# A two-layer gated cross-attention kernel: one K piece stored once, V stores on another queue, context loads ahead of the stores

## Chip, cores and metric

The kernel runs on one core of a Trainium2 chip. Its time is the device time of one execution, in microseconds (us); a comparison takes the median of several executions. Five queues of instructions work side by side and meet at semaphores: TensorE (PE in the rows), VectorE (DVE), ScalarE (ACT), GpSimd (POOL) and SyncE (SP), which here does nothing but issue DMAs.

## What is computed

Two layers of cross-attention with a gated feed-forward part, for 8 batches of 512 tokens of width 512. The change touches what lies between two parts of it: the second layer's window attention needs keys and values of the context `ctx_1024`, and the first layer's second part needs a choice of tokens (a routing iteration of 50 steps, then the best 256 of 512).

```python
# the choice of tokens (layer 0), once for the queries (256) and once for keys and values (512)
def body(ab, _):
    a, bb = ab
    a = EPS * (logk - jax.nn.logsumexp((s + bb) / EPS, axis=-1, keepdims=True))
    bb = -jax.nn.relu(s + a)
    return ((a, bb), None)
(a, bb), _ = jax.lax.scan(body, (zeros, -s), None, length=50)
scores = jnp.exp((s + a + bb) / EPS)
sel_scores, sel_idx = jax.lax.top_k(scores, num_tokens)
...
# the context projections (layer 1): key = value = ctx_1024, 16 heads of 32
k = split(jnp.einsum('btc,oc->bto', key, wk) + bk)
v = split(jnp.einsum('btc,oc->bto', value, wv) + bv)
```

## The kernel before

The program is a row of six phases, one after another, with a barrier of all engines between two of them (`program`): token attention, local attention, **the phase of context projections and token choice** (`phase_route`), heavy attention, window attention (`phase_window`) and the feed-forward part. An operand that needs more than 16 bits of precision is split into a high and a low f16 piece, and a product is three matmuls.

In `phase_route` two jobs share the engines. DVE iterates the choice of tokens: seven windows of seven steps (lines 1180 to 1198), and 32 rounds of `max`, `max_index`, `match_replace` (lines 1211 to 1216). ACT takes part in every window with an exponential and a logarithm. Beside it the projections of the eight batches run, with all buffers doubled:

- SP loads the context of batch b, 1 MB, into `CX` (line 1009).
- ACT scales it (line 1084) and copies it to f16 (line 1088): `split(b)`. POOL forms the low piece (line 1035), and counts `clow`.
- PE waits for `clow` and multiplies: four K jobs (48 matmuls, line 1065), four V jobs (48 matmuls, line 1067). Six PSUM banks hold the results.
- ACT takes a K job out twice, as f32 and f16 (lines 1096 and 1099, `keys`), POOL forms its low piece (line 1038, `klow`); ACT takes a V job out (line 1106, `values`).
- SP stores K and V to DRAM (`stored`, lines 987 to 994): three stores of 512 KB for K, since the high piece is stored twice, and one of 1 MB for V.

Three orders written out by hand matter here. ACT's list of pieces is K of batch b, then `split(b + 1)`, then V of batch b; during the windows it takes three pieces each (`piece`, line 1111 and below). SP's list is: the loads of weights and constants, contexts 0 and 1, then for each batch from 1 on the stores of the batch before it, and then the next context load, which waits for `clow`; the 4 MB of weights for the next phase are issued behind context 3 (`load_ahead`). PE's list is all eight batches, and then twelve small transposes of the choice (lines 1072 to 1076), after which DVE copies the result out (line 1224) and SP stores it (lines 1016 to 1018).

`phase_window` reads K back into 96 partitions, high, low and high piece, with one DMA per batch (line 1928), and V with another (line 1930).

Of the kernel before, what the change touches and what calls it, by code (L numbers as in the profile page):

```python
# [7 lines left out]
f16 = mybir.dt.float16  # L8
# [5 lines left out]
B, S, D = 8, 512, 512  # L14
P = 128
TT = S // P
# [15 lines left out]
SEED = 140  # L32
# [904 lines left out]
def phase_route(nc, used, a, s_route, sel, qsel, qidx, ks, vs, stat, ahead):  # L937
# [14 lines left out]
    with ExitStack() as ctx:  # L952
# [33 lines left out]
        with nc.Block() as block:  # L986
            def stored(sp, b):
                u = b % 2
                sp.wait_ge(sem["klow"], SEED + 4 * b + 4)
                for c, piece in enumerate((0, 1, 0)):  # L990
                    dst = ks[b, DH * c:DH * c + DH, :, :].rearrange("d (j v) n -> v d j n", v=4)
                    sp.dma_start(dst, KH[:, u, piece, :, :]).then_inc(sem[f"kout{u}"], 16)
                sp.wait_ge(sem["vdone"], SEED + 4 * b + 4)
                sp.dma_start(vs[b, :, :], VX[:, u, :, :].rearrange("p t n -> p (t n)")).then_inc(sem[f"vout{u}"], 16)

            @block.sync
            def _(sp):
                sp.dma_start(WKV[:, 0, :], a["xwkT"].rearrange("p c n -> p (c n)")).then_inc(sem["weights"], 16)
                sp.dma_start(WKV[:, 1, :], a["xwvT"].rearrange("p c n -> p (c n)")).then_inc(sem["weights"], 16)
                sp.dma_start(BKC[:, :], a["xbk"]).then_inc(sem["weights"], 16)  # L1000
                sp.dma_start(IDF[:, :], a["idf"]).then_inc(sem["const"], 16)
                sp.dma_start(LK[:, :], a["router_k"]).then_inc(sem["const"], 16)
                sp.dma_start(BASE[:, :], a["batch_base"]).then_inc(sem["const"], 16)
                sp.dma_start(SA[:, :, :, :].rearrange("p b r t -> p b (r t)"), s_route.rearrange("b p n -> p b n")).then_inc(sem["loaded"], 16)
# [12 lines left out]
                sp.dma_start(qsel, QSEL[:, :, :]).then_inc(sem["stored"], 16)  # L1017
                sp.dma_start(qidx, QIDX[:, :, :]).then_inc(sem["stored"], 16)
                sp.wait_ge(sem["stored"], SEED + 48)
                loaded_ahead(sp, ahead, sem)  # L1020
                for u in range(2):
                    sp.wait_ge(sem[f"kout{u}"], SEED + 48 * (B // 2))
                    sp.wait_ge(sem[f"vout{u}"], SEED + 16 * (B // 2))
# [17 lines left out]
            def _(pe):  # L1041
# [6 lines left out]
                for b in range(B):  # L1048
                    u = b % 2
                    pe.wait_ge(sem["clow"], SEED + b + 1)  # L1050
# [18 lines left out]
                pe.wait_ge(sem["rows"], SEED + 1)  # L1069
                pe.wait_ge(sem["copied"], SEED + 2)  # L1070
                for t in range(TT):
                    pe.transpose(ps[1][:, 24 * t:24 * t + R2], OUTW[:, P * t:P * t + P], IDF[0:R2, 0:R2])
                    pe.transpose(ps[1][:, 24 * t + R2:24 * t + 24], OUTN[:, P * t:P * t + P], IDF[0:B, 0:B])
                for t in range(QT2):
                    pe.transpose(ps[1][:, 128 + B * t:128 + B * t + B], QW[:, P * t:P * t + P], IDF[0:B, 0:B])
                    last = pe.transpose(ps[1][:, 192 + B * t:192 + B * t + B], IF[:, P * t:P * t + P], IDF[0:B, 0:B])
                last.then_inc(sem["turned2"], 1)

            @block.scalar
            def _(act):  # L1080
# [9 lines left out]
                def keys(b, j):  # L1090
# [6 lines left out]
                    if j == 0 and b >= 2:  # L1097
                        act.wait_ge(sem[f"kout{u}"], SEED + 48 * (b // 2))
# [711 lines left out]
def phase_window(nc, used, a, x2, x3, own, ahead, room, ks, vs, stat):  # L1810
# [14 lines left out]
    with ExitStack() as ctx:  # L1825
# [67 lines left out]
        with nc.Block() as block:  # L1893
            @block.sync
            def _(sp):
# [5 lines left out]
                def body(n, b, u):  # L1901
# [293 lines left out]
            def _(pe):  # L2195
# [44 lines left out]
                def body(n, b, u):  # L2240
# [6 lines left out]
                    for p in range(PAIRS):  # L2247
# [21 lines left out]
                        if held(n, 0):  # L2269
                            t, hp = divmod(p, HP)  # L2270
                            w = P * tiles(t)
                            if p == 0:
                                pe.wait_ge(sem[f"kv{u}"], (b - u) * 16 + (SEED + 32))
# [523 lines left out]
def program(nc, a, out, x1, x1l, xr, s_route, sel, qsel, qidx, x2, x3):  # L2797
# [8 lines left out]
    with ExitStack() as ctx:  # L2806
# [3 lines left out]
        ks = nc.dram_tensor("s_ks", (B, 96, 16, S), f16).ap()  # L2810
# [102 lines left out]
```

## Time and profile before

| | us |
|---|---|
| median of 3 runs | 3503.09 |
| lowest and highest run | 3494.69, 3511.93 |
| the profiled execution, its own time | 3493.53 |
| its span, first to last instruction | 3491.90 |
| PE busy in the span | 2852.5 (82%) |
| DVE busy | 1798.5 (52%) |
| ACT busy | 1277.1 (37%) |
| POOL busy | 637.8 (18%) |
| SP's first DMA of the changed phase, of the next phase | at 1202.08, at 1478.15 |
| PE busy between these two | 180.22 of 276.20 |

The phases do not overlap, so the phase in question can be read alone: all that shortens the stretch between 1202 and 1478 shortens the program. Shares over the whole span say little of it. In the profile's rows "idle before" is the time that an engine stood still ahead of an instruction, and the arrow behind it names what ended that. A DMA's row on SP's queue lasts as long as its issue, and "to landing" is counted from there to the arrival of its data.

### The profile page before, as it was taken

The page shows a single profiled execution, that of the slowest core. Times are in us where ns is not written, and L with a number is a line of the kernel's source. Part 1 is how long each engine was busy: PE and PEld are TensorE (multiplying, and loading weights), DVE is VectorE, ACT ScalarE, POOL GpSimd, SP SyncE. Part 2 cuts the span into 40 slices and gives each one's busy share as a digit, 9 for nine tenths or more (in the row PEclk, how much of TensorE's full clock was granted, in tenths as well). Part 3 has the DMA queues.
Part 4 walks back from the last instruction along what each step waited for, and adds up shares of the span by engine and source line. Part 5 has one row for each costly group of instructions (what it writes and reads, how often), then busy time and mean ns, then how long its engine had stood idle before and what let it go on. Part 6 is the DMA issues. An engine that isn't in the chain of part 4 may idle for free. (4 is left out here: it accounts for less than half of the span.)

```text
span 3491.9 us, 74541 instructions
## 1 busy us (share of the span) xinstructions
PE 2852.5 (82%) x28460; PEld 1556.0 (45%) x28460; DVE 1798.5 (52%) x4069; ACT 1277.1 (37%) x2906; POOL 637.8 (18%) x392
## 2 busy tenths in 40 slices
PE   4777744999999668659999995598989847999998
PEld 2444422555555423225445452255656533444443
DVE  5777656555553287053333332566666546454443
ACT  3555532333343354323333332244454423222221
POOL 4454530000010033110111102111111121001000
PEclk9899877999999879779999997699999978999999
DMA  4424221111110215311212112433333230111111
GB/s 148 122 73 108 73 44 61 51 51 63 50 63 26 75 60 190 122 72 49 91 62 67 55 49 81 125 104 99 88 101 104 75 99 25 37 49 60 36 36 37
DMA packets 127458, 260.06 MB, mean 74 GB/s; under 512 B 15233, under 2 KB 57345, under 8 KB 118097
## 3 DMA queue, kind: packets, MB, share of 16 engines
q1 hardware_dynamic: 121120, 234.68, 21.4%
q0 software_dynamic: 6016, 20.98, 2.6%
q8 instruction: 216, 3.54, 0.4%
q14 instruction: 106, 0.86, 0.1%
HBM read 167.18 MB, written 75.60 MB: 70 GB/s over the span
## 5 line engine op out<-in xcount | busy, mean ns | idle before, releaser
L2180 DVE CUSTOM_DVE_ANT_0 c_junk<-c_pa,c_maskf 128x384 bf16<-128x384 f32 (+2 forms) x512 | 217.8, 455 | 218.6 <-PE c_pa L2280 213.1
L2026 ACT ACTIVATE c_px<-c_pb,c_ue 128x768 f32<-128x768 f32 (+2 forms) x256 | 189.7, 741 | 278.8 <-PE c_pb L2264 278.0
L2750 PE MATMUL d_ps<-d_xs,d_wfs 128*128 128x512 f16 x1024 | 247.3, 385 | 10.9 <-DVE d_bfs L2627 5.1
L2764 PE MATMUL d_ps<-d_wps,d_hs 128*128 128x512 f16 x1024 | 246.9, 381 | 2.8 <-DVE second_room L2702 1.7
L2528 ACT ACTIVATE d_hf<-d_ps,d_bfc,d_fsc 128x512 f32<-128x512 f32 x128 | 99.4, 777 | 398.9 <-PE d_ps L2751 398.9
L236 ACT ACTIVATE a_pr<-a_ps,a_nm 128x128 f32<-128x128 f32 x512 | 182.0, 373 | 155.6 <-DVE a_nm L290 132.9
L2681 DVE TENSOR_SCALAR d_hs<-d_hf,d_hsc 128x512 f16<-128x512 f32 x128 | 66.4, 519 | 290.7 <-ACT d_hf L2528 289.9
L778 DVE TENSOR_REDUCE b_mx<-b_pa 128x2 f32<-128x384 f32 x128 | 71.3, 557 | 236.1 <-PE b_pa L866 236.0
L829 PE MATMUL b_pw<-b_xs,b_ws 128*128 128x512 f16 x768 | 181.4, 387 | 10.9 <-DVE b_qs L755 7.6
L2260 PE MATMUL c_pb<-c_qs,c_ks 98*128 98x128 f16 x1152 | 132.3, 222 | 49.1 <-ACT c_px L2026 38.2
L1625 DVE TENSOR_REDUCE h_mx<-h_pa 128x2 f32<-128x1024 f32 x64 | 78.4, 1224 | 181.2 <-PE h_pa L1724 181.2
L2750 PEld LDWEIGHTS d_ps<-d_xs,d_wfs 128*128 128x128 f16 x1024 | 101.2, 99 | 137.1 <-issue 13.1
L2764 PEld LDWEIGHTS d_ps<-d_wps,d_hs 128*128 128x128 f16 x1024 | 98.2, 98 | 125.4 <-DVE second_room L2702 15.8
L287 DVE TENSOR_REDUCE a_mx<-a_ps 128x4 f32<-128x512 f32 x128 | 88.0, 688 | 122.4 <-PE a_ps L351 110.8
L351 PE MATMUL a_ps<-a_kh,a_qo 128*128 128x512 f32 x256 | 145.8, 654 | 0.0
L1065 PE MATMUL r_pc<-r_cs,r_wkvs 128*128 128x512 f16 x384 | 95.8, 415 | 60.5 <-POOL r_cs L1035 60.5
L2280 PE MATMUL c_pa<-c_ks,c_qs 96*128 96x384 f16 (+2 forms) x512 | 114.9, 293 | 31.6 <-DMA c_qs<-c_qhl 18.8
L584 ACT ACTIVATE b_px<-b_pb,b_ue 128x512 f32<-128x512 f32 x128 | 88.0, 688 | 129.1 <-PE b_pb L903 125.4
L1446 ACT ACTIVATE h_px<-h_pb,h_ue 128x512 f32<-128x512 f32 x128 | 88.0, 687 | 99.9 <-PE h_pb L1741 98.7
L2260 PEld LDWEIGHTS c_pb<-c_qs,c_ks 98*128 98x128 f16 x1152 | 78.3, 98 | 101.9 <-ACT c_px L2026 64.5
L1983 POOL TENSOR_TENSOR c_ots<-room,c_ots 128x512 f16<-128x512 f32 x32 | 39.5, 1235 | 445.1 <-ACT c_ots L2061 445.1
L829 PEld LDWEIGHTS b_pw<-b_xs,b_ws 128*128 128x128 f16 x768 | 73.3, 100 | 96.4 <-issue 9.2
(483 smaller groups left out, 6630.3 us busy)
## 6 DMA issues: line engine op xcount, KB each, us to landing
room<-s_x SPq DMA_DIRECT2D x25, 1024.0 KB, 6.0
second_room<-s_x SPq DMA_DIRECT2D x16, 1024.0 KB, 5.8
s_ks<-r_kh SPq DMA_DIRECT2D x24, 512.0 KB
c_ks<-s_ks SPq DMA_DIRECT2D x8, 1536.0 KB, 9.5
c_qs<-c_qhl SPq DMA_DIRECT2D x192, 64.0 KB, 2.1
a_xc<-in_x_th SPq DMA_DIRECT2D x9, 1024.0 KB, 4.8
room<-s_xr SPq DMA_DIRECT2D x9, 1024.0 KB, 9.4
d_x<-s_x SPq DMA_DIRECT2D x9, 1024.0 KB, 5.4
```

The lines of the kernel that those rows point to most:

```text
L236: last = act.activation(PR[:, r % 3, g, :], pS[r % 3][:, P * g:P * g + P], ACT.Exp, bias=NM[:, r % 4, g:g + 1], scale=SCALE, accum_out=SM[ ...
L287: dve.reduce_max(MX[:, :], pS[r % 3][:, :].rearrange("p (g n) -> p g n", n=P), axis=AX.X).then_inc(sem["step"], 1)
L351: pe.matmul(pS[r % 3][:, :], QO[:, r % 4, 0:P], KH[:, u, r, :], start=False, stop=True).then_inc(sem["scores"], 1)
L829: last = pe.matmul(w[:, :], WS[:, one, c, o:o + P], XS[:, s, two, c, :], start=first, stop=final)
L1065: last = pe.matmul(w[:, :], WKVS[:, 0, one, o:o + P], CS[:, u, two, S * c:S * c + S], start=first, stop=final)
L2026: act.activation(PX[:, r % 4, :, 0:w], pB[:, :, 0:w], ACT.Exp, scale=UE[:, 0:1]).then_inc(sem["exp"], 1)
L2180: dve.tensor_tensor_reduce(out=JUNK[:, (2 * p + e) % 4, 0:w].unsqueeze(1), in0=pA[e][:, 0:w].unsqueeze(1), in1=MASKF[:, 3 * P - w:].unsque ...
L2260: last = pe.matmul(out, KS[0:98, v, h, P * kt:P * kt + P], QS[0:98, v, h, P * t:P * t + P], start=k == 0, stop=False, skip_group_check=True)
L2280: pe.matmul(pA[e][:, 0:w], QS[0:96, u, h, P * t:P * t + P], KS[0:96, u, h, P * (t + 1) - w:P * (t + 1)], start=True, stop=True).then_inc(s ...
L2528: act.activation(HF[:, f % 2, :], pW[ring.bank["f", f]][:, :], ACT.Gelu, bias=BFC[:, f:f + 1], scale=FSC[:, 0:1]).then_inc(sem["hempty"], 1)
L2750: pe.matmul(w[:, :], WFS[:, c, P * f:P * f + P], XS[:, u, v, c, :], start=c + v == 0, stop=False)
L2764: pe.matmul(pO[t][:, :], HS[:, v, g % NH, P * t:P * t + P], WPS[:, g, :], start=g + v == 0, stop=False, skip_group_check=True)
```

## The change

Five edits in `phase_route`, the first of which reaches into `phase_window`:

1. `stored` writes the high K piece once, so a batch has two K stores; `s_ks` has 64 rows a batch where it had 96. `phase_window` loads the 64 rows, and the first 32 of them once more into partitions 64 to 95, so it issues two DMAs for K where it issued one.
2. The V store leaves `stored`; ACT issues it behind the last V job of a batch, after a wait for its own `vdone`.
3. SP issues the context load of batch b ahead of the stores of batch b - 2; the next phase's 4 MB of weights are issued right behind contexts 0 and 1.
4. At the head of SP's list the routing scores and constants come ahead of the projection weights.
5. PE's twelve transposes go ahead of the last batch, and SP's stores of the choice ahead of the last K stores.

```diff
             def stored(sp, b):
                 u = b % 2
                 sp.wait_ge(sem["klow"], SEED + 4 * b + 4)
-                for c, piece in enumerate((0, 1, 0)):
+                for c, piece in enumerate((0, 1)):
                     dst = ks[b, DH * c:DH * c + DH, :, :].rearrange("d (j v) n -> v d j n", v=4)
                     sp.dma_start(dst, KH[:, u, piece, :, :]).then_inc(sem[f"kout{u}"], 16)
-                sp.wait_ge(sem["vdone"], SEED + 4 * b + 4)
-                sp.dma_start(vs[b, :, :], VX[:, u, :, :].rearrange("p t n -> p (t n)")).then_inc(sem[f"vout{u}"], 16)
...
-                for b in range(B):
-                    u = b % 2
-                    if b >= 2:
-                        sp.wait_ge(sem["clow"], SEED + b - 1)
-                    sp.dma_start(CX[:, u, :], a["ctxT"][b, :, :, :].rearrange("p c n -> p (c n)")).then_inc(sem[f"c{u}"], 16)
-                    if b == 3:
-                        load_ahead(sp, ahead, sem)
-                    if b >= 1:
-                        stored(sp, b - 1)
-                stored(sp, B - 1)
+                context(0)
+                context(1)
+                load_ahead(sp, ahead, sem)
+                for b in range(2, B):
+                    sp.wait_ge(sem["clow"], SEED + b - 1)
+                    context(b)
+                    stored(sp, b - 2)
+                stored(sp, B - 2)
                 sp.wait_ge(sem["out"], SEED + 1)
...
+                stored(sp, B - 1)
                 sp.wait_ge(sem["stored"], SEED + 48)
...
+                    if t == TT - 1:
+                        act.wait_ge(sem["vdone"], SEED + 4 * b + 4)
+                        act.dma_start(vs[b, :, :], VX[:, u, :, :].rearrange("p t n -> p (t n)")).then_inc(sem[f"vout{u}"], 16)
...
-                        sp.dma_start(KS[0:96, 1 - u, :, :].rearrange("p h s -> p (h s)"),
-                                     ks[bass.ds(b + 1, 1), :, :, :].rearrange("o p h s -> (o p) (h s)")).then_inc(s, 16)
+                        for at, rows in ((0, 64), (64, 32)):
+                            sp.dma_start(KS[at:at + rows, 1 - u, :, :].rearrange("p h s -> p (h s)"),
+                                         ks[bass.ds(b + 1, 1), 0:rows, :, :].rearrange("o p h s -> (o p) (h s)")).then_inc(s, 16)
```

The order of the instructions at three places follows. The first is SP's list early in the phase, before and then after; `r_cx` is the context buffer, `s_ks` and `s_vs` the stored K and V, `second_room` the place of the next phase's weights.

```order
L1009 DMA r_cx<-in_ctxT 128x2048 x2
L992 DMA s_ks<-r_kh 4x128x512 x3
L994 DMA s_vs<-r_vx 128x2048
L1009 DMA r_cx<-in_ctxT 128x2048
L992 DMA s_ks<-r_kh 4x128x512 x3
L994 DMA s_vs<-r_vx 128x2048
L1009 DMA r_cx<-in_ctxT 128x2048
L90 DMA second_room<-in_hwqT 128x2048
```

```order
L1005 DMA r_cx<-in_ctxT 128x2048 x2
L90 DMA second_room<-in_hwqT 128x2048
L90 DMA second_room<-in_hwkT 128x2048
L90 DMA second_room<-in_hwvT 128x2048
L90 DMA second_room<-in_hwoT 128x2048
L1005 DMA r_cx<-in_ctxT 128x2048
L992 DMA s_ks<-r_kh 4x128x512 x2
L1005 DMA r_cx<-in_ctxT 128x2048
L992 DMA s_ks<-r_kh 4x128x512 x2
```

Context 2 moved from behind the stores of batch 0 to ahead of them, and the same holds for every later one; the V stores are gone from this list.

The second is ACT's list around the V jobs of batch 2, before and then after; `r_kw` and `r_kh` are K taken out as f32 and f16.

```order
L1084 ACTIVATE r_cx<-r_cx,r_invs 128x2048
L1088 CAST r_cs<-r_cx 128x2048
L1106 ACTIVATE r_vx<-r_pc,r_unv 128x512 x4
L1096 ACTIVATE r_kw<-r_pc,r_bks,r_unk 128x512
L1099 ACTIVATE r_kh<-r_pc,r_bks,r_unk 128x512
```

```order
L1086 ACTIVATE r_cx<-r_cx,r_invs 128x2048
L1090 CAST r_cs<-r_cx 128x2048
L1108 ACTIVATE r_vx<-r_pc,r_unv 128x512 x4
L1111 DMA s_vs<-r_vx 128x2048
L1098 ACTIVATE r_kw<-r_pc,r_bks,r_unk 128x512
L1101 ACTIVATE r_kh<-r_pc,r_bks,r_unk 128x512
```

The V store now stands between the last V job of a batch and the first K job of the next.

The third is the end of PE's list in the phase, before and then after; the jobs with `r_pc` are the projections, those with `r_ps` the transposes.

```order
L1065 MATMUL r_pc<-r_cs,r_wkvs 128x512 x48
L1067 MATMUL r_pc<-r_wkvs,r_cs 128x512 x48
L1072 MATMUL r_ps<-r_idf,r_outw 128x16
L1073 MATMUL r_ps<-r_idf,r_outn 128x8
L1072 MATMUL r_ps<-r_idf,r_outw 128x16
L1073 MATMUL r_ps<-r_idf,r_outn 128x8
```

```order
L1059 MATMUL r_ps<-r_idf,r_if 128x8
L1058 MATMUL r_ps<-r_idf,r_qw 128x8
L1059 MATMUL r_ps<-r_idf,r_if 128x8
L1076 MATMUL r_pc<-r_cs,r_wkvs 128x512 x48
L1078 MATMUL r_pc<-r_wkvs,r_cs 128x512 x48
```

The twelve transposes moved from behind the last batch's matmuls to ahead of them.

## Rows read from the trace of the kernel before

**Rows 1.** Waits, 1202 to 1520: who waited for whom, total us, times, longest.
```profile
PE r_pc L1065 <- POOL r_cs L1035: 60.5, 6, 27.7
ACT r_cx L1084 <- DMA r_cx<-in_ctxT: 24.0, 3, 10.1
```

**Rows 2.** Timeline of PE: start, length, line, operation, [idle before]; K jobs, first transpose.
```profile
1299.36 12.69 PE L1065 MATMUL r_pc<-r_cs,r_wkvs 128*128 128x512 f16 x48 [10.31 <-POOL r_cs L1035]
...
1327.96 12.05 PE L1065 MATMUL r_pc<-r_cs,r_wkvs 128*128 128x512 f16 x48 [5.55 <-POOL r_cs L1035]
...
1359.69 13.24 PE L1065 MATMUL r_pc<-r_cs,r_wkvs 128*128 128x512 f16 x48 [9.32 <-POOL r_cs L1035]
...
1383.13 10.52 PE L1065 MATMUL r_pc<-r_cs,r_wkvs 128*128 128x512 f16 x48
...
1410.90 13.24 PE L1065 MATMUL r_pc<-r_cs,r_wkvs 128*128 128x512 f16 x48 [6.89 <-POOL r_cs L1035]
...
1434.33 10.52 PE L1065 MATMUL r_pc<-r_cs,r_wkvs 128*128 128x512 f16 x48
...
1455.15 0.23 PE L1072 MATMUL r_ps<-r_idf,r_outw 16*128 16x16 f32 x1
```

**Rows 3.** Timeline of ACT: a window's logarithm, two late K jobs, split(5), last V job.
```profile
1276.82 0.20 ACT L1138 ACTIVATE r_lg<-r_c 16x1 f32<-16x1 f32 x1 [3.80 <-DVE r_mn L1189]
...
1279.35 0.76 ACT L1096 ACTIVATE r_kw<-r_pc,r_bks,r_unk 128x512 f32<-128x512 f32 x1
...
1282.11 0.78 ACT L1096 ACTIVATE r_kw<-r_pc,r_bks,r_unk 128x512 f32<-128x512 f32 x1
...
1374.31 2.00 ACT L1084 ACTIVATE r_cx<-r_cx,r_invs 128x2048 f32<-128x2048 f32 x1
...
1455.25 0.69 ACT L1106 ACTIVATE r_vx<-r_pc,r_unv 128x512 f32<-128x512 f32 x1 [1.90 <-PE r_pc L1067]
```

**Rows 4.** Timeline of POOL: the low piece of context 5.
```profile
1378.31 4.07 POOL L1035 TENSOR_TENSOR r_cs<-r_cx,r_cs 128x2048 f16<-128x2048 f32 x1 [2.66 <-ACT r_cs L1088]
```

**Rows 5.** Timeline of SP's queue: head of the phase, stores of batch 4, next phase.
```profile
1203.42 0.65 SPq L1001 DMA_DIRECT2D r_idf<-in_idf  x1
...
1205.58 1.71 SPq L1009 DMA_DIRECT2D r_cx<-in_ctxT  x2
...
1375.68 10.20 SPq L992 DMA_DIRECT2D s_ks<-r_kh  x3
1385.93 5.31 SPq L994 DMA_DIRECT2D s_vs<-r_vx  x1
1391.28 1.63 SPq L1009 DMA_DIRECT2D r_cx<-in_ctxT  x1
...
1478.15 0.34 SPq L1354 DMA_DIRECT2D h_ga<-in_gamma  x1
```

**Rows 6.** Busy time by stretch: engines, PE's granted clock, DMA share, GB/s.
```profile
1335.40:1340.40 5.00, 5.00 (x25) 2.26 (x24) 4.85 (x11) 2.71 (x5) 2.31 (x2) 1.00 0.27 97
...
1472.00:1478.00 6.00, 0.00 (x0) 0.00 (x0) 0.00 (x0) 0.00 (x0) 0.00 (x0) 0.50 0.01 1
...
2250.00:2760.00 510.00, 460.67 (x6798) 302.51 (x6802) 316.52 (x1197) 246.58 (x437) 74.54 (x60) 0.99 0.36 100
```

**Rows 7.** One line's DMAs on SP: issue in ns, least, median, most.
```profile
L992 SPq DMA_DIRECT2D s_ks<-r_kh x24: 564/2926/14349, 1261.3 to 1451.6; - x24
...
L1009 SPq DMA_DIRECT2D r_cx<-in_ctxT x8: 432/972/1767, 1205.6 to 1413.6; - x8
```

**Rows 8.** DMA issues: what, count, KB each, median us from issue to landing.
```profile
s_vs<-r_vx SPq DMA_DIRECT2D x8, 1024.0 KB, 13.3
...
s_x<-second_room SPq DMA_DIRECT2D x8, 1024.0 KB, 5.3
...
r_sa<-s_s_route SPq DMA_DIRECT2D x1, 32.0 KB, 6.1
```

**Rows 9.** Timeline of DVE: the choice of tokens is copied out.
```profile
1456.09 0.26 DVE L1224 COPY r_sel<-r_ps 128x96 f32<-128x96 f32 x1 [81.91 <-PE r_ps L1076]
```

More of the change, by code:

```diff
@@ L989, in stored @@
                 sp.wait_ge(sem["klow"], SEED + 4 * b + 4)
-                for c, piece in enumerate((0, 1, 0)):
+                for c, piece in enumerate((0, 1)):
                     dst = ks[b, DH * c:DH * c + DH, :, :].rearrange("d (j v) n -> v d j n", v=4)
                     sp.dma_start(dst, KH[:, u, piece, :, :]).then_inc(sem[f"kout{u}"], 16)
-                sp.wait_ge(sem["vdone"], SEED + 4 * b + 4)
-                sp.dma_start(vs[b, :, :], VX[:, u, :, :].rearrange("p t n -> p (t n)")).then_inc(sem[f"vout{u}"], 16)
             @block.sync
             def _(sp):
+                sp.dma_start(SA[:, :, :, :].rearrange("p b r t -> p b (r t)"), s_route.rearrange("b p n -> p b n")).then_inc(sem["loaded"], 16)
+                sp.dma_start(IDF[:, :], a["idf"]).then_inc(sem["const"], 16)
+                sp.dma_start(LK[:, :], a["router_k"]).then_inc(sem["const"], 16)
+                sp.dma_start(BASE[:, :], a["batch_base"]).then_inc(sem["const"], 16)
                 sp.dma_start(WKV[:, 0, :], a["xwkT"].rearrange("p c n -> p (c n)")).then_inc(sem["weights"], 16)
@@ L1000, in _, with context @@
                 sp.dma_start(BKC[:, :], a["xbk"]).then_inc(sem["weights"], 16)
[L1001 to L1004, printed above, removed]
-                for b in range(B):
-                    u = b % 2
-                    if b >= 2:
-                        sp.wait_ge(sem["clow"], SEED + b - 1)
-                    sp.dma_start(CX[:, u, :], a["ctxT"][b, :, :, :].rearrange("p c n -> p (c n)")).then_inc(sem[f"c{u}"], 16)
-                    if b == 3:
-                        load_ahead(sp, ahead, sem)
-                    if b >= 1:
-                        stored(sp, b - 1)
-                stored(sp, B - 1)
+                def context(b):
+                    sp.dma_start(CX[:, b % 2, :], a["ctxT"][b, :, :, :].rearrange("p c n -> p (c n)")).then_inc(sem[f"c{b % 2}"], 16)
+                context(0)
[6 more added lines that the diff above has]
+                stored(sp, B - 2)
                 sp.wait_ge(sem["out"], SEED + 1)
@@ L1021, in _ @@
                 for u in range(2):
-                    sp.wait_ge(sem[f"kout{u}"], SEED + 48 * (B // 2))
+                    sp.wait_ge(sem[f"kout{u}"], SEED + 32 * (B // 2))
                     sp.wait_ge(sem[f"vout{u}"], SEED + 16 * (B // 2))
@@ L1049, in _ @@
                     u = b % 2
+                    if b == B - 1:
+                        pe.wait_ge(sem["rows"], SEED + 1)
+                        pe.wait_ge(sem["copied"], SEED + 2)
+                        for t in range(TT):
+                            pe.transpose(ps[1][:, 24 * t:24 * t + R2], OUTW[:, P * t:P * t + P], IDF[0:R2, 0:R2])
+                            pe.transpose(ps[1][:, 24 * t + R2:24 * t + 24], OUTN[:, P * t:P * t + P], IDF[0:B, 0:B])
+                        for t in range(QT2):
+                            pe.transpose(ps[1][:, 128 + B * t:128 + B * t + B], QW[:, P * t:P * t + P], IDF[0:B, 0:B])
+                            last = pe.transpose(ps[1][:, 192 + B * t:192 + B * t + B], IF[:, P * t:P * t + P], IDF[0:B, 0:B])
+                        last.then_inc(sem["turned2"], 1)
                     pe.wait_ge(sem["clow"], SEED + b + 1)
@@ L1068, in _ @@
                         last.then_inc(sem["full"], 1)
[L1069 to L1077, printed above, removed]
             @block.scalar
@@ L2809, in program @@
         stat = ctx.enter_context(nc.sbuf_tensor("stat", [P, 16], f32))
-        ks = nc.dram_tensor("s_ks", (B, 96, 16, S), f16).ap()
+        ks = nc.dram_tensor("s_ks", (B, 64, 16, S), f16).ap()
         vs = nc.dram_tensor("s_vs", (B, P, TT * 16 * 32), f32).ap()
```

4 lines of the change are left out of this document (2 added, 2 removed).

## Prediction

> **What bounds the kernel now.** I read the phase between 1202 and 1478 us alone, since a barrier stands at each end of it. First the waits of that stretch: PE's largest wait by far is for POOL's low piece of the context, and ACT, which feeds POOL, waited 24.0 us in three pieces for the load of the context itself [rows 1]. Then PE's timeline: the starts of the batches' K jobs show which batches came late. Batch 2 starts at 1299.36 behind a hole of 10.31 us, batches 3, 4 and 6 behind holes of 5.55, 9.32 and 6.89 us, and batches 5 and 7 behind none [rows 2]. So the three waits of ACT for a DMA are the three holes, and the hole ahead of batch 2 has another cause: up to there ACT hands out its pieces window by window of the choice of tokens, and no row names a DMA. It stays.
>
> SP's queue tells why the loads are late. For batch 4 the three K stores hold it for 10.20 us and the V store for 5.31 us, and only then, at 1391.28, the next context load goes out [rows 5]. A store blocks the queue and the load stands behind it. Where the load is in time, as for batch 5, the chain fits just so: `split(5)` begins at 1374.31 [rows 3], POOL has the low piece at 1378.31 + 4.07 = 1382.38 [rows 4], and PE starts batch 5 at 1383.13 [rows 2], 0.75 us later. With every load in time PE is therefore the bound from batch 2 on.
>
> **Edit 3, loads ahead of stores.** Context b is now issued when `clow` of batch b - 2 is counted, about when PE starts that batch, and ACT asks for it half a batch later than PE starts batch b - 1, some 30 us after the issue. The three holes go. What is late next is PE itself, so a batch costs what batch 7 costs: 1455.15 - 1434.33 = 20.82 us. Batch 2 keeps its start after a hole, and its first matmuls at the lower clock: 1327.96 - 1299.36 - 5.55 = 23.05 us. Before, batches 2 to 7 took 1455.15 - 1299.36 = 155.79 us. After: 23.05 + 5 x 20.82 = 127.15 us. **Gain 28.6 us**, of which 21.8 are the three holes, and the rest is the lower clock with which PE comes out of a hole: batch 4 takes 1383.13 - 1359.69 = 23.44 us, 2.6 more than batch 7. That PE holds its higher clock without holes is seen in the window phase, 0.99 granted over 510 us [rows 6]. The 4 MB of weights issued early stand behind contexts 0 and 1 in the queue and have 30 us until context 2 is issued: nothing on the path.
>
> **Edit 5, transposes.** They ran from 1455.15 to 1456.09 [rows 2, 9], 0.94 us, behind the last batch; now they delay it by as much: **-0.9 us**. Their input was ready 81.91 us ahead of that copy [rows 9], and the last batch now starts some 27 us earlier, so PE finds it ready. The three stores of the choice leave the tail with them.
>
> **Edit 2, the V store on ACT.** Moved bytes cost nothing new; what counts is the time T for which ACT stands at the issue, with the next batch's K jobs queued behind it. No row has a DMA on ACT's queue. The nearest by size is the context load, also 128 rows of 8 KB, 0.43 to 1.77 us, median 0.97 [rows 7]; from the other side the V store on SP, 5.31 us [rows 5], and as the far end 14.35 us, the longest K issue [rows 7]. I take 1 us, because SP's 5.31 us came behind three K stores in the same queue. What hides it: ACT ends V job 3 0.79 us after PE's batch (1455.25 + 0.69 - 1455.15) [rows 2, 3]. PE has the fourth K job ready at 10.4 us, half of 20.82. Late K jobs follow each other in (1282.11 - 1279.35) / 2 = 1.38 us [rows 3], so three need 4.1 us and the first may start at 6.3. T may be 6.3 - 0.79 - 0.1 = 5.4 us, and with the 0.75 us to spare 6.1 us, before PE waits. In the windows only the V store of batch 0 meets the choice of tokens, and ACT idles 3.80 us there ahead of the logarithm [rows 3]. Cost: **0**.
>
> The Trainium skill says ("DMA: Bandwidth & Descriptors", Issuing engines are not separate DMA queues) that DMAs issued from different engines run on the same 16 DMA engines, and that several issuers save only the initiating time, usually small. By that rule edit 2 gives nothing; the 5.31 us of a V store on SP are not small, but my sum takes nothing from them either.
>
> **Edit 1, K stored once.** A K store moves 512 KB; in a stretch with nothing else in flight the DMA share is 0.27 and the rate 97 GB/s [rows 6], so a store takes 5.4 us, on about four of sixteen engines. Per batch those four now carry two K stores, 10.8 us, and their sixteenth each of a V store and a context load, 131 KB at 24 GB/s, 5.4 us: 16.2 us of 20.82. Before it was 21.6 us, more than PE's batch. So the edit pays no term of its own, but without it edit 3 would end on the transfers. In `phase_window` SP issues eight more DMAs. By a context load's issue, median 0.97 us [rows 7], that is 0 to 7.8 us; I take 0, since these loads are issued a whole batch ahead and none of PE's waits there names them.
>
> **Edit 4, order at the head.** Four small loads, from 1203.42 to 1205.58 [rows 5], now go out ahead of the weights. DVE's first reduction waits for the weights, and all else in the phase for that: **-2.2 us**. The bounds are 0 (the weights leave later, so a gain is excluded) and 6.1 us, the landing time of the scores load [rows 8], if the weights stand behind all its small pieces.
>
> **The tail.** Before, PE's end at 1455.15 to the next phase's first DMA at 1478.15 [rows 2, 5] is 23.0 us; transfers end at about 1472 [rows 6], so the close takes 6.15. After: 0.79 for V job 3, 0.1, the V store's landing, 6.15. That landing was 13.3 us behind the K stores; a 1 MB store alone took 5.3 [rows 8]. K stores of a batch start 1375.68 - 1359.69 - 2.6 = 13.4 us after its first K job [rows 2, 5] and end 10.8 later, at 24.2; V is issued at 21.7. I take 5.3 + 2.5 = 7.8 us, nearer to the lone store. Tail 14.8, **gain 8.2 us** (2.7 to 10.7).
>
> **Sum.** 28.6 - 0.9 + 0 + 0 - 2.2 + 8.2 = 33.7 us. Against the profiled execution's own 3493.53 us that gives 3459.8; that execution lies 9.6 us under the median 3503.09 of the three runs. The four executions have a mean of 3500.8, and from that I forecast **3467 us**.
>
> **Rivals.**
> - *Little of the rest is gained.* V lands after 13.3 us as before, the head costs 6.1, the window phase up to 7.8: 28.6 - 0.9 + 2.7 - 6.1 - 7.8 = 16.5 us, so 3484 from the mean, 3487 from the median. For it: all three are bounds that rows show. Against it: they have no common cause.
> - *The K stores' engines become the bound.* Each of the four carries 393 KB per batch and must keep 18.9 GB/s for 20.82 us; seen were 24. If two queues that interleave bring it to 14.2, a batch takes 27.6 us, and 5 x 6.8 eats all: 3500 us. For it: before, these engines had 21.6 us of work per batch. Against: that rate was held with V stores beside it.
> - *Slower: ACT stands at its DMA.* If the issue on ACT takes as long as the longest K issue, T = 14.35, each of five batches loses 14.35 - 6.1 = 8.25 us and the window with the first V store 10.5: 51.7 us lost against 33.7, so 3519 us. It decides from 5 (T - 6.1) + (T - 3.8) = 33.7, T = 11.3 us. For it: SP stood 14.35 us once. Against: that was behind 4 MB of weights in the same queue.
>
> The Trainium skill's page "DMA: Bandwidth & Descriptors" (Rules for kernel authors, the row on all 16 engines) says that an outermost dimension under 16 confines a DMA to that many engines; the K store's is 4. The share of 0.27 agrees. That is the second rival as a rule: the stores should be given another shape before they are reordered.
>
> **How the numbers follow.** Forecast 0.75, little gained 0.12, engines bound 0.07, ACT slower 0.05, others 0.01. The best bounds give 28.6 - 0.9 + 10.7 = 38.4 us, with batch 2's slow start of 2.2 us gone too 40.6: 3453 from the profiled execution. The upper end is the first rival from the median, 3487. About 0.5%, 17.5 us, is what a measurement of this kernel can tell from no change. Faster by more 0.87, within it 0.08, slower 0.05.
>
> **What would show it.** PE's K jobs of batches 3 to 7 start 20.8 us apart with no hole behind POOL; ACT waits for no context load; a V store on ACT's queue takes under 5.4 us; the first K job starts near 1246; from PE's last V job to the next phase's first DMA some 15 us. The prediction is wrong if ACT's K jobs start late behind the V store, if the K stores' issue pushes a context load behind ACT's need, or if a later phase gives the time back.

## The result, and the profile after

| | before | after |
|---|---|---|
| median of 7 runs each, on one chip (us) | 3503.11 | 3480.90 |
| lowest and highest run | 3492.28, 3513.90 | 3466.93, 3483.66 |
| ratio, 95% interval | | 0.9929 [0.9913, 0.9944] |
| the profiled execution, its own time and its span | 3493.53, 3491.90 | 3482.01, 3480.4 |
| all ahead of the changed phase | 1202.08 | 1213.93 |
| phase of context projections and token choice | 276.07 | 242.06 |
| heavy attention | 676.80 | 677.38 |
| window attention | 692.06 | 701.59 |
| feed-forward part | 644.89 | 645.44 |

A phase is counted from a DMA at its head on SP's queue to the one at the head of the next, the same ones in every kernel. The two spans differ by 11.5 us, the medians by 22. The table says why: the part ahead of the changed phase, whose code is the same, took 11.85 us longer in the execution that was profiled after. Over the thirteen profiled executions of this study it took 1202 to 1222 us. So the phases are compared one by one. The changed phase gained 34.0 us, and the window phase lost 9.5. Together that is 24.5 us of 3503, a ratio of 0.9930, which is what the timed runs show.

First the changed phase. This is the timeline of PE in the kernel after, with the K jobs of batches 2 to 7 and the first of the twelve transposes; it answers to [rows 2].

```profile
1311.73 12.58 PE L1076 MATMUL r_pc<-r_cs,r_wkvs 128*128 128x512 f16 x48 [8.63 <-POOL r_cs L1036]
...
1334.51 10.52 PE L1076 MATMUL r_pc<-r_cs,r_wkvs 128*128 128x512 f16 x48
...
1355.23 10.52 PE L1076 MATMUL r_pc<-r_cs,r_wkvs 128*128 128x512 f16 x48
...
1375.95 10.52 PE L1076 MATMUL r_pc<-r_cs,r_wkvs 128*128 128x512 f16 x48
...
1396.67 10.52 PE L1076 MATMUL r_pc<-r_cs,r_wkvs 128*128 128x512 f16 x48
...
1417.48 0.23 PE L1055 MATMUL r_ps<-r_idf,r_outw 16*128 16x16 f32 x1
...
1418.32 10.53 PE L1076 MATMUL r_pc<-r_cs,r_wkvs 128*128 128x512 f16 x48
```

The holes ahead of batches 3, 4 and 6 are gone, and so are the slow first matmuls that stood behind them: batches 3 to 6 take 20.72 us each (1355.23 - 1334.51). Batch 2 keeps its hole and takes 22.78. The transposes delay batch 7 by 21.65 - 20.72 = 0.93 us. From batch 2 to the end of batch 7 it is 1418.32 + 20.72 - 1311.73 = 127.3 us, where it was 155.8.

ACT's timeline behind the V jobs of batch 4, with the store on its own queue (ACTq), answers to [rows 3]:

```profile
1376.15 0.69 ACT L1108 ACTIVATE r_vx<-r_pc,r_unv 128x512 f32<-128x512 f32 x1 [1.90 <-PE r_pc L1078]
1376.87 0.34 ACTq L1111 DMA_DIRECT2D s_vs<-r_vx  x1
1378.74 0.78 ACT L1098 ACTIVATE r_kw<-r_pc,r_bks,r_unk 128x512 f32<-128x512 f32 x1 [1.90 <-PE r_pc L1076]
```

The issue holds ACT for 0.34 us, and of the 1.90 us until PE's next K job is ready 1.53 are left behind it: there is room. SP's queue for the same batch, and then the first DMA of the next phase, answers to [rows 5]:

```profile
1368.50 3.11 SPq L992 DMA_DIRECT2D s_ks<-r_kh  x2
1375.23 4.13 SPq L1005 DMA_DIRECT2D r_cx<-in_ctxT  x1
...
1455.99 0.33 SPq L1359 DMA_DIRECT2D h_ga<-in_gamma  x1
```

Two K stores hold SP for 3.11 us, where three took 10.20. The context load still stands 4.13 us at its issue while those stores move, but it is a batch early. The tail, from PE's end to the next phase's first DMA, is 1455.99 - 1439.05 = 16.94 us, where it was 23.0 (PE's end is the start of the last batch plus 20.72 us; before, it is the start of the transposes, 1455.15). Its stretches, in the same columns as [rows 6]:

```profile
1434.00:1439.00 5.00, 5.00 (x25) 2.16 (x22) 0.00 (x0) 1.37 (x2) 0.00 (x0) 1.00 0.24 75
1439.00:1444.00 5.00, 0.22 (x1) 0.00 (x0) 0.00 (x0) 0.69 (x1) 0.00 (x0) 0.82 0.67 232
1444.00:1449.00 5.00, 0.00 (x0) 0.00 (x0) 0.00 (x0) 0.00 (x0) 0.00 (x0) 0.50 0.28 99
1449.00:1456.00 7.00, 0.00 (x0) 0.00 (x0) 0.00 (x0) 0.00 (x0) 0.00 (x0) 0.50 0.01 2
```

The V store is the busy stretch in the middle (0.67). What each queue still moves is shown by its packets, MB and share of the 16 engines: from 1444 to 1449, where `q10` is ACT's queue with the V store and `q1` SP's with the K stores, and then from 1448 to 1450.

```profile
q10 hardware_dynamic: 51, 0.33, 17.6%
q1 hardware_dynamic: 167, 0.17, 10.1%
```
```profile
q1 hardware_dynamic: 54, 0.05, 7.5%
```

V and K end nearly together: the V store lands 8.3 us after its issue, at 1448.3, and the K stores end last, some 1 us later.

Then the window phase. PE's waits for the rows of running maxima `c_mt`, in the window phase (total us, times, longest), of before and of after:

```profile
PE c_pb L2260 <- DMA c_qs<-c_mt: 4.9, 6, 1.2
```
```profile
PE c_pb L2266 <- DMA c_qs<-c_mt: 11.2, 6, 2.4
```

PE's busy time in the phase is nearly the same, 562.27 and 562.01 us, so the 9.5 us are idle time of PE, and 6.3 of it stand in this one row; others grew by 0.6 to 1.4 us. The queue of SP in one body of this phase (a pass over a batch) shows where these rows stand, before and then after:

```profile
2476.72 0.36 SPq L1928 DMA_DIRECT2D c_ks<-s_ks  x1
2477.28 0.37 SPq L1930 DMA_DIRECT2D c_v<-s_vs  x1
...
2484.13 1.15 SPq L1910 DMA_DIRECT2D c_qs<-c_mt  x2
```
```profile
2457.82 1.21 SPq L1934 DMA_DIRECT2D c_ks<-s_ks  x2
2459.32 0.36 SPq L1936 DMA_DIRECT2D c_v<-s_vs  x1
...
2465.21 1.16 SPq L1915 DMA_DIRECT2D c_qs<-c_mt  x2
```

Two loads of 4 KB are issued behind 2.5 MB of K and V on the same queue. With two K loads the V load is issued 1.50 us after the first of them, where it was 0.56. The small loads themselves are issued no later, 7.4 us behind the first K load in both; what is late is their landing. Over the whole phase, from issue to landing (least, median and most), before and then after:

```profile
DMA to landing us min/median/max: 1.6/2.2/6.4
```
```profile
DMA to landing us min/median/max: 1.6/2.2/7.6
```

What PE sees of it, before and then after:

```profile
2490.90 0.28 PE L2260 MATMUL c_pb<-c_qs,c_ks 98*128 98x128 f16 x2 [1.02 <-DMA c_qs<-c_mt]
...
2491.89 0.49 PE L2280 MATMUL c_pa<-c_ks,c_qs 96*128 96x384 f16 x2
```
```profile
2472.67 0.28 PE L2266 MATMUL c_pb<-c_qs,c_ks 98*128 98x128 f16 x2 [1.71 <-DMA c_qs<-c_mt]
...
2474.29 0.84 PE L2286 MATMUL c_pa<-c_ks,c_qs 96*128 96x384 f16 x2
```

From the K load's issue to this matmul it is 14.18 us before and 14.85 after, so the hole is 0.7 us longer. Behind the longer hole the same two matmuls take 0.84 us instead of 0.49. The five microseconds behind the hole, before and then after (the last three columns are the granted clock, the DMA share and GB/s):

```profile
2490.80:2495.80 5.00, 4.90 (x50) 2.81 (x51) 3.12 (x10) 1.63 (x3) 0.00 (x0) 1.00 0.44 98
```
```profile
2472.60:2477.60 5.00, 4.93 (x25) 2.52 (x25) 1.44 (x5) 1.37 (x2) 0.00 (x0) 0.66 0.35 77
```

After 1.02 us of idleness the granted clock stayed at its higher level (1.00, 2.4 GHz); after 1.71 us it stood at the lower one for part of the time (0.66). PE is as busy as before and gets through fewer matmuls (25 records against 50). The whole body takes 75.5 us instead of 73.2: 0.7 is the hole, and 68.23 - 66.63 = 1.6 is PE's own slower work.

Of the five bodies that can be set side by side this one lost the most; from K load to K load they got longer by 1.1, 1.0, 2.3, 2.1 and 1.0 us. The lower clock is not the rule either. The next body of the kernel after has a longer hole, and behind it a clock of 1.00:

```profile
2549.05 0.28 PE L2266 MATMUL c_pb<-c_qs,c_ks 98*128 98x128 f16 x2 [2.40 <-DMA c_qs<-c_mt]
```
```profile
2549.00:2554.00 5.00, 4.95 (x50) 2.81 (x51) 2.48 (x9) 1.67 (x3) 0.00 (x0) 1.00 0.31 70
```

Of the six holes in the kernel after, 1.67 to 2.40 us long, one alone brought the lower clock. The length of the hole alone does not decide it, and what does stays open.

### The profile page after: what moved, and what is told of

Same layout as the page of the kernel before. It is cut to its first block and busy times, and to the rows that moved or that the text cites. A ratio compares the mean times of both kernels' runs of the same rounds, so it can differ in the third digit from the quotient of the medians.

```text
span 3480.4 us, 74547 instructions
## 1 busy us (share of the span) xinstructions
PE 2854.5 (82%) x28460; PEld 1558.5 (45%) x28460; DVE 1795.6 (52%) x4069; ACT 1277.1 (37%) x2906; POOL 638.2 (18%) x392
## 5 line engine op out<-in xcount | busy, mean ns | idle before, releaser
L351 PE MATMUL a_ps<-a_kh,a_qo 128*128 128x512 f32 x256 | 149.2, 668 | 0.0
L829 PEld LDWEIGHTS b_pw<-b_xs,b_ws 128*128 128x128 f16 x768 | 73.5, 100 | 96.9 <-issue 10.2
```

The costliest lines, as they stand in the source:

```text
L351: pe.matmul(pS[r % 3][:, :], QO[:, r % 4, 0:P], KH[:, u, r, :], start=False, stop=True).then_inc(sem["scores"], 1)
L829: last = pe.matmul(w[:, :], WS[:, one, c, o:o + P], XS[:, s, two, c, :], start=first, stop=final)
```

## The experiments

Each profile gives the two phases that matter. The last columns set what they say of the whole program beside what was timed: (3503.1 + change of both phases against before) / 3503.1, and the measured ratio. The tail is counted from the end of PE's last projection, without the transposes. "PE idle" is the window phase less PE's busy time in it.

| kernel | changed phase | tail | window phase | PE idle | ratio from the phases | ratio timed |
|---|---|---|---|---|---|---|
| before | 276.07 | 23.1 | 692.06 | 129.8 | 1 | 1 |
| after | 242.06 | 16.9 | 701.59 | 139.6 | 0.9930 | 0.9929 [0.9913, 0.9944] |
| split_only | 276.69 | 22.9 | 701.87 | 136.3 | 1.0030 | 1.0026 [1.0005, 1.0047] |
| k_thrice | 247.76 | 22.6 | 692.38 | 129.7 | 0.9920 | 0.9905 [0.9884, 0.9926] |
| ahead_only | 248.56 | 27.1 | 690.40 | 129.5 | 0.9917 | 0.9925 [0.9903, 0.9947] |
| v_on_sp | 243.50 | 17.2 | 702.16 | 136.6 | 0.9936 | 0.9941 [0.9919, 0.9964] |
| old_head | 242.10 | 17.0 | 698.72 | 136.0 | 0.9922 | 0.9926 [0.9903, 0.9949] |
| late_ctx | 242.68 | 16.9 | 723.29 | 149.2 | 0.9994 | 0.9969 [0.9955, 0.9984] |
| mid_ctx | 243.00 | 16.9 | 690.74 | 131.0 | 0.9902 | 0.9901 [0.9872, 0.9931] |
| mid_thrice | 248.89 | 22.9 | 690.61 | 128.6 | 0.9918 | 0.9935 [0.9910, 0.9959] |
| before_mid | 274.69 | 23.2 | 693.64 | 127.8 | 1.0001 | 0.9986 [0.9972, 0.9999] |
| k16 | 236.65 | 11.1 | 698.98 | 135.3 | 0.9907 | 0.9905 [0.9876, 0.9934] |
| best | 234.65 | 11.1 | 690.93 | 130.4 | 0.9879 | 0.9880 [0.9856, 0.9904] |

In all but two rows (late_ctx and before_mid) the phases give a ratio inside the timed interval. The window phase of a kernel with one K load in the old place is 690.4 to 692.4, and PE's idle time in it 129.5 to 129.8; with two K loads there it is 698.7 to 702.2, idle 135.3 to 139.6. The two groups don't overlap. Their means lie 9.1 us apart, and 7.1 of these are idle time of PE.

**split_only: the two K loads alone, in the kernel before.** `s_ks` keeps its 96 rows and three stores.

```diff
-sp.dma_start(KS[0:96, 1 - u, :, :]..., ks[bass.ds(b + 1, 1), :, :, :]...)
+for at, rows in ((0, 64), (64, 32)):
+    sp.dma_start(KS[at:at + rows, 1 - u, :, :]..., ks[bass.ds(b + 1, 1), 0:rows, :, :]...)
```

> The kernel before, with only the K load of the window phase in two DMAs (64 rows, and the first 32 once more). Queue theory: the window phase goes from 692 to about 701 us, the phase of projections stays at 276, and the program is 9 to 10 us slower than before. Drift: the window phase stays at 692, the program is the same.

The window phase takes 701.87 us, as in the kernel after, and PE waits 11.1 us for `c_mt`. The changed phase is untouched, and the whole program gets slower by 0.26% [0.05%, 0.47%]. So the loss is that of the second K load.

**k_thrice: the kernel after without edit 1.** Three K stores, one K load.

```diff
-for c, piece in enumerate((0, 1)):
+for c, piece in enumerate((0, 1, 0)):
...
-for at, rows in ((0, 64), (64, 32)):
-    sp.dma_start(KS[at:at + rows, 1 - u, :, :]..., ks[bass.ds(b + 1, 1), 0:rows, :, :]...)
+sp.dma_start(KS[0:96, 1 - u, :, :]..., ks[bass.ds(b + 1, 1), :, :, :]...)
```

> The changed kernel with its first edit undone: K stored three times into 96 rows, one K load in the window phase. Queue theory (the window phase's 9.6 us are lost because the K load in two DMAs holds SP's queue 0.8 us longer, so that V and the small rows of the running maxima behind it land later): the window phase returns from 702 to 692 us (give or take 2). The projections: four DMA engines get 16.2 + 5.4 = 21.6 us of work for a batch, so batches 3 to 7 start 21.6 us apart instead of 20.7, about 4 us in all, and the last K stores put 5 us on the tail. Rival, drift (the window phase was slow by chance, as the earlier phases were, whose code is the same): the window phase stays within 2 us of 702 or moves without order. Rival, no transfer bound: batches stay 20.7 us apart.

The window phase is back at 692.38, with this row of PE's waits:

```profile
PE c_pb L2265 <- DMA c_qs<-c_mt: 4.1, 6, 1.2
```

In the changed phase the batches stay 20.72 us apart, with three K stores. One batch of it, between two K jobs, in the columns of the windows:

```profile
1375.48:1396.20 20.72, 20.72 (x98) 9.41 (x96) 9.55 (x24) 12.10 (x14) 8.93 (x5) 1.00 0.48 175
```

PE is busy for all of the 20.72 us, and all DMA engines together move 175 GB/s. The K stores, though, are at their limit. These are the packets from 1328.9 to 1393.7 us, and then, in the kernel after, those from 1366.5 to 1369.6:

```profile
DMA packets 5510, 11.04 MB, mean 170 GB/s; under 512 B 132, under 2 KB 4740, under 8 KB 4740
```
```profile
DMA packets 15, 0.11 MB, mean 34 GB/s; under 512 B 2, under 2 KB 2, under 8 KB 2
```

K moves in packets of 1 KB, 1536 for three stores. So 4740 - 132 = 4608 packets are three batches' K stores in 64.8 us, 21.6 us for a batch, just what the expectation said of the four engines. With two K stores these engines have a pause in each batch, the second row. But PE does not wait for the stores: they fall behind by 0.9 us a batch, and over eight batches, with two buffers for K, ACT never waits for one. So in a phase of this length edit 3 does not end on the transfers without edit 1; edit 1 is worth only the tail, 22.63 - 16.94 = 5.7 us. Against 9.1 us in the window phase (the mean of five profiles with two loads there, 700.7, less that of three with one, 691.6) it costs more than it brings. The timed ratios, 0.9905 and 0.9929, lie that way but their intervals overlap.

**ahead_only: edit 3 alone in the kernel before.** Context loads ahead of the stores and the weights behind contexts 0 and 1; three K stores, V on SP, old head, transposes last.

```diff
-for b in range(B):
...
+context(0); context(1); load_ahead(sp, ahead, sem)
+for b in range(2, B):
+    sp.wait_ge(sem["clow"], SEED + b - 1)
+    context(b)
+    stored(sp, b - 2)
+stored(sp, B - 2)
```

> The kernel before with the context loads ahead of the stores and the next phase's weights issued early, and nothing else (K stored three times, V stores on SP, head and tail as before). If the loads' place in the queue was the cause of PE's holes, the three holes ahead of batches 3, 4 and 6 go. By the transfer bound of four engines batches come 21.6 us apart or more, and since SP now waits for V before the next load, perhaps 22; so batches 2 to 7 take 131 to 134 us instead of 155.8, the phase about 253 to 256 instead of 276, the window phase stays at 692. If instead the place of the V store counted, holes stay and the phase takes over 265.

The phase takes 248.56 us, less than the 253 to 256 expected from a spacing of 21.6 us: this edit alone gives 27.5 of the 34.0 us, and the batches are 20.72 us apart with the most traffic on SP's queue. The tail grows by 4 us to 27.1: PE ends sooner, and SP still stands 14.6 us at the last three K stores. The timed ratio is that of the whole change, since this kernel keeps the one K load.

**v_on_sp: the kernel after without edit 2.**

```diff
 sp.dma_start(dst, KH[:, u, piece, :, :]).then_inc(sem[f"kout{u}"], 16)
+sp.wait_ge(sem["vdone"], SEED + 4 * b + 4)
+sp.dma_start(vs[b, :, :], VX[:, u, :, :]...).then_inc(sem[f"vout{u}"], 16)
...
-act.dma_start(vs[b, :, :], VX[:, u, :, :]...)
```

> The changed kernel with edit 2 undone: V stores go back to SP behind a batch's two K stores; all else as changed. Theory (edit 2 is worth the tail alone): batches 3 to 7 stay 20.72 us apart, and the last V store lands behind two K stores, so the tail grows from 16.9 to about 22 us and the phase from 242.1 to about 247. Rival (the V store keeps a context load from going out in time): holes behind POOL come back, one or more of 5 us, and the phase takes over 252. Second rival (a different issuer gains nothing): phase 242 and tail 17. Window phase 701 to 702 by all of them, since the two K loads stay. Ratio to before 0.994 to 0.995 by the theory.

The first theory missed: the tail is 17.19 us, not 22. SP issues the last V store 8.4 us after it began with the K stores and stands 1.84 us there, and the transfers end as late with either issuer. Here V ends last, 10.0 us after its issue and behind the K stores in one queue; in the kernel after it is K, by some 1 us. Edit 2 gives nothing that these runs can tell. The Trainium skill says the same ("DMA: Bandwidth & Descriptors", Issuing engines are not separate DMA queues): another issuer adds no bandwidth and saves only the time of initiating. Here a tail of 17.19 and one of 16.94 agree with it, and the time saved, 1.84 us on SP against 0.34 on ACT, lay on no path.

**old_head: the kernel after without edit 4.** The weights go out first again, then the constants and the scores.

> The changed kernel with the order of the phase's first loads as before (projection weights first, scores last). By the prediction the new order costs 2.2 us, so batch 2 starts 95.7 us after the phase's first DMA instead of 97.8 and the phase takes 240 us instead of 242. Rival: the choice of tokens gains from its scores being first; then batch 2 starts at 97.8 or later.

The phase takes 242.10 us against 242.06. The first DMAs do what was said: DVE's first reduction starts 1224.12 - 1213.93 = 10.19 us into the phase in the kernel after, and 1214.96 - 1206.59 = 8.37 with the old head. But batch 2 starts at 97.80 and at 97.55. What lies between shows in two engines' timelines, first of the kernel after and then with the old head:

```profile
1239.80 0.74 DVE L1194 SCALAR_TENSOR_TENSOR r_mn<-r_e,r_c,r_invk 16x512 f32<-16x512 f32 x1
...
1250.18 4.07 POOL L1036 TENSOR_TENSOR r_cs<-r_cx,r_cs 128x2048 f16<-128x2048 f32 x1 [1.18 <-ACT r_cs L1090]
```
```profile
1230.00 8.98 POOL L1032 TENSOR_TENSOR r_wkvs<-r_wkv,r_wkvs 128x2048 f16<-128x2048 f32 x2 [9.90 <-ACT r_wkvs L1136]
...
1230.63 4.43 DVE L1194 SCALAR_TENSOR_TENSOR r_mn<-r_e,r_c,r_invk 16x512 f32<-16x512 f32 x1
...
1244.36 4.05 POOL L1036 TENSOR_TENSOR r_cs<-r_cx,r_cs 128x2048 f16<-128x2048 f32 x1 [5.38 <-ACT r_cs L1090]
```

With the old head the last step of DVE's first window takes 4.43 us instead of 0.74; POOL's work on the weights begins 0.63 us ahead of it and lies beside it. POOL then has the first low context 1244.36 - 1206.59 = 37.8 us into the phase, against 36.3 in the kernel after. So in this pair the 1.8 us are given back within the first windows. That the two engines disturb each other is read from these rows, not shown by a run.

One pair of profiles does not settle it, however. The six kernels with the old head (before, split_only, ahead_only, before_mid, old_head, best) start batch 2 at 95.70 to 97.66 us, 96.9 in the mean, and the seven with the new one at 97.78 to 98.60, 98.1 in the mean. The groups just miss each other, and other edits differ within them. By their means the new head costs some 1.3 us, of which this pair shows 0.25.

**late_ctx: the loads for the next body behind the row exchange of row block 2.** The kernel after, with `context()` of `phase_window` moved.

```diff
-if held(n, 1) and held(n, -1):
-    sp.wait_ge(sem["pv"], after(b - 1, PAIRS // 2, PAIRS // 2 - 1))
-if held(n, 1) and n >= 0:
-    context()
 result(2, -1)
...
 shift_rows(2, 0)
+if held(n, 1) and held(n, -1):
+    sp.wait_ge(sem["pv"], after(b - 1, PAIRS // 2, PAIRS // 2 - 1))
+if held(n, 1) and n >= 0:
+    context()
```

> The changed kernel with the window phase's K and V loads issued later in a body: behind the small rows of row block 2 and ahead of the second half of the queries, where nothing small follows for some 14 us. Queue theory: PE's waits for those small rows (11.2 us in the changed kernel, 4.9 before) nearly vanish and the lower clock after them too; the window phase takes 685 us (682 to 689) instead of 702, the program about 16 us less than the changed kernel. Drift or another cause: the window phase stays near 702.

The expected time was missed by far: 723.29 us. The wait for `c_mt` is gone, and another took its place, since V now comes too late:

```profile
PE c_pa L2286 <- DMA c_v<-s_vs: 15.2, 5, 3.6
```

PE's granted clock fell to 0.90 over the phase. The loads have an early end and a late one to their time, and this place is past the late one.

**mid_ctx: the same loads one row block earlier,** behind `shift_rows(1, 0)`.

> The changed kernel with the window phase's K and V loads issued between the small rows of row block 1 and the first half of the queries: later than now by some 9 us, earlier than in the run that issued them behind row block 2 (PE waited there for V, 15.2 us, five times). Queue theory: the rows of block 1 no longer stand behind 2.5 MB, those of block 2 come when the loads have landed (13 us), and K and V are there some 12 us ahead of PE's need; the window phase takes 686 us (683 to 690) instead of 701.6. If PE's need is earlier than I read, or the queries behind the loads come late, the window phase stays over 700.

Here the wait for `c_mt` falls to 2.7 us (4 times, longest 0.8), and the window phase takes 690.74 with two K loads, little more than the 683 to 690 expected, but not the 686. A wait on POOL, 3.7 us in the kernel after, has grown:

```profile
POOL room L2004 <- DMA room<-s_x: 20.0, 8, 3.4
```

It stands behind the same loads now, and PE's rows show nothing of it. So the second K load costs nothing once no small load is queued behind it.

**mid_thrice and before_mid: one K load in that place,** in the kernel after without edit 1, and in the kernel before.

> The changed kernel with edit 1 undone (three K stores, one K load) and the K and V loads behind the row exchange of the first row block. Theory (place in the queue): the window phase takes 690 to 691 as with two K loads in that place, so the second K load costs nothing there. Rival (the second K load has a price of its own, by bytes): 2 us or more below the 690.7 measured with two K loads in that place. The context phase takes 248 with its tail of 22.6 by both. Ratio to before 0.990 to 0.992.

> The kernel before with one edit in the window phase: the next batch's K and V loads are issued behind the row exchange of the first row block (shift_rows(1, 0)) instead of ahead of it. It tells whether the small loads of the row maxima are late behind the big loads even with one K load. Theory (the place in the queue is what matters, and the second K load only made it worse): PE's wait on these maxima falls from 4.9 us to under 3, and the window phase from 692.1 to 688 to 691. Rival (only the second K load does harm): wait and phase stay as before, 692. Context phase 276 by both; ratio to before 0.998 to 1.000.

mid_thrice gives 690.61, as with two loads in that place (690.74): the theory of the place held, and a second K load has no price of its own there that one profile can tell. The bytes are the same with one load or two. before_mid missed its theory: PE's wait for `c_mt` is gone there (no row), and the phase takes 693.64, not 688 to 691. PE's idle time did fall, from 129.8 to 127.8 us, but PE was busy for 565.86 us instead of 562.27 with the same matmuls, at a granted clock of 0.92 instead of 0.93. Over these profiles PE's busy time in the phase scatters between 559.8 and 565.9, late_ctx aside, so 2 us of idle time are below what one profile of the phase tells.

**k16: a K store as four DMAs of 32 partitions.** The kernel after, with the destination's group of four written out.

```diff
-sp.dma_start(dst, KH[:, u, piece, :, :])
+for v in range(4):
+    sp.dma_start(dst[v, :, :, :], KH[DH * v:DH * v + DH, u, piece, :, :])
```

> The changed kernel with each K store in four DMAs of 32 partitions, so that a store's outermost dimension is 32 where it was 4. If the outermost dimension sets the number of DMA engines, a K store of 512 KB runs on 16 engines: the DMA share in a stretch with K stores alone rises from 0.27 to over 0.6, the last V store lands sooner, and the tail from PE's last V job falls from 16.9 to 13 or 14 us; batches stay 20.7 us apart. If it does not, share and tail stay, and SP issues four times as many DMAs for nothing.

The last K stores, a stretch beside PE's last V jobs, and what follows it:

```profile
1426.00:1431.00 5.00, 4.85 (x23) 2.00 (x21) 0.00 (x0) 1.19 (x3) 0.00 (x0) 1.00 0.72 149
1431.00:1436.00 5.00, 0.00 (x0) 0.00 (x0) 0.00 (x0) 0.57 (x1) 0.00 (x0) 0.75 0.51 210
1436.00:1441.70 5.70, 0.00 (x0) 0.00 (x0) 0.00 (x0) 0.00 (x0) 0.00 (x0) 0.50 0.00 1
```

The DMA share of the K stores is 0.72, where it was 0.24 in the same place of the kernel after, and the rate 149 GB/s, where it was 75. The K stores are done about when PE is, the V store then lands in 3.9 us instead of 8.3, and the tail falls from 16.94 to 11.08 us, further than the 13 or 14 expected, and the phase by 5.4. The share and the tail agree with the Trainium skill's rule ("DMA: Bandwidth & Descriptors", Rules for kernel authors, the row on all 16 engines) that an outermost dimension under 16 confines a transfer: it is 32 here, and was 4. A store is also four DMAs here instead of one, and no run separates that from the shape.

**best: mid_ctx, k16 and the old head together.**

> The three edits together on top of the changed kernel: K and V loads of the window phase behind row block 1, K stores on 16 engines, old order at the head. If they add up: phase of projections 236 to 238 us, window phase 686, the program 19 to 22 us less than the changed kernel and about 45 less than before (ratio 0.987). If the smaller tail or the head overlap with another wait, less.

3458.86 us, ratio 0.9880 [0.9856, 0.9904]: 234.65 and 690.93 us in the two phases. The gains of the parts add up, but the window phase is 690.9, not the 686 expected, and the first phase is 2.0 us below k16's, with batch 2 starting at 96.77 us instead of 98.60. It beats both kernels.

## Why the prediction was right, and where it was wrong

**Edits 3 and 5.** Forecast 28.6 - 0.9 = 27.7 us; measured 155.8 - 127.3 = 28.5. Batches 3 to 6 took 20.72 us (20.82 forecast), batch 2 22.78 (23.05), the transposes 0.93 (0.94). The mechanism is shown by ahead_only.

**Edit 2.** T was taken as 1 us and is 0.34; it costs nothing, as forecast. The rival that ACT stands at its DMA falls: it needed 11.3 us. v_on_sp adds that the edit also brings nothing.

**The tail.** Forecast 8.2 us, measured 6.1. The sign and most of the size came. The prediction let V's landing end last, and V landed in 8.3 us (7.8 forecast); but the K stores, which the sum had done 3.4 us after PE, end some 10 us after it. They ran at 75 GB/s (0.24) beside PE, not at the 97 that the sum used, and then beside V. k_thrice (22.6) and k16 (11.1) show that the K stores set the tail: with half as many again, or in a shape that runs on more engines, it moves by 5.7 and 5.9 us.

**Edit 1, in the changed phase.** "Without it edit 3 would end on the transfers" fell with k_thrice and ahead_only: three K stores, and the batches stay 20.72 us apart. The sum of 21.6 us itself was right, since the K stores of k_thrice took 21.6 us a batch. What it left out is that the stores may fall behind PE by 0.9 us a batch for as long as the two buffers last, and eight batches are not enough to use that up. The second rival, K engines that lose their rate when two queues interleave, falls too: in the kernel after they have a pause in each batch.

**Edit 1, in the window phase: the term that missed.** It was taken as 0, "since these loads are issued a whole batch ahead and none of PE's waits there names them". It costs 9.5 us in the profiled pair, past the bound of 7.8 that the issue alone gave. The loads themselves are a batch ahead, as read. But the rows of maxima stand behind them in the same queue, and PE does wait for these: the wait names `c_mt`, and it was in the profile of before, 4.9 us in six pieces. split_only shows the cause by the edit alone, k_thrice by its removal, mid_ctx by the place in the queue. All these loads share SP's queue in every run, so no run separates the order of the queue from the load on the DMA engines as what delays the small ones. The step that failed is therefore the question that was asked of the row of waits: who waits for this load, and not also who waits for what is queued behind it. The prediction named the sign ("if a later phase gives the time back") and, in its first rival, a price of up to 7.8 us.

**Edit 4.** Forecast -2.2 us; the delay of DVE is there (1.8). In the pair before and after, batch 2 starts 0.5 us later (97.28 and 97.80), and over all profiles the new head costs some 1.3 us. The sign was right and the size too large. The first K job, looked for near 1246 or some 44 us into the phase, came 40.5 us into it (1254.40 - 1213.93), earlier than the 42.0 before.

**The sum.** The changed phase gained 34.0 us, forecast 33.7, with the misses of the tail (-2.1), of the head (+1.7) and of edits 3 and 5 (+0.8) against each other; that the total came so close is in part luck. The window phase took 9.5 of it, and that leaves 24.5; the medians differ by 22.2, and the time is 3480.9 us where 3467 was forecast. The time is near that of the rival "little gained" (3484), but by one of its three bounds alone: V landed in 8.3 us, not 13.3, and the head cost 0.5 to 1.3 us, not 6.1. That the time still lies in the range is owed to this rival, which set the range's upper end.

## What to carry to other kernels

When a load is added to a queue, look at the wait of whatever is issued behind it on that queue, however small and however early the load itself is; a row with a wait of 1 us there says that there is no cover left. Where a phase is bound by one engine, only what keeps that engine supplied is worth moving: here one edit of five, the loads ahead of the stores, gave 27.5 of 34.0 us. Compare phase by phase where the rest of the program varies by more than the change.

## What the runs showed of the hardware beyond that

- Six holes of 1.67 to 2.40 us stood at the same place of six bodies in the kernel after. Behind five of them, the longest too, the granted clock of the next 5 us was 1.00, and behind one, of 1.71 us, 0.66. That body took 2.3 us longer, with 0.7 us more of waiting.
- Two loads of 4 KB, issued 7 us after 2.5 MB on the same queue, were what PE waited for 14.2 and 14.9 us after the first of these big loads went out. Such loads land 2.2 us after their issue in the median, and at most 6.4 us (before) and 7.6 us (after).
- Three K stores of 512 KB, a V store and a context load of 1 MB each kept the K stores moving for 21.6 us a batch (k_thrice), and PE, which hands on a batch every 20.72 us, waited for none of them in eight batches.
- Parts of the program whose code was the same took from 1202 to 1222 us in different executions, more than most of the edits are worth.
